# Gathering all 32 columns of a step by GpSimd in the maximum passes of a graph network kernel

## The diff under test

In the maximum passes all 32 columns of a step are gathered. The lists of picked sources, the comparisons, the products with the one-hot matrices, the sums of their parts, and the splitting of the node features into parts at the start of each maximum pass are gone, with the tiles and the semaphores that they used. The sum passes, the adjacency and the scans stay.

```diff
-PICK = 8
-PICKED = [[7, 15], [7]]
...
@@ GpSimd
-            def edge_pass(q, n, slots):
+            def edge_pass(q, n):
...
-                        for s in slots[hf]:
+                        for s in range(HALF):
                             gather(msg[:, hf, s, :], table, idx_stage[:, hf, s:s + 1], q["gathered"][n][hf])
...
@@ SyncE
-                    sp.wait_ge(hot_ready[0], r * 2 + (2 * STEPS + 1) * n + hf + 1)
-                    load_picks(r + 1, hf)
                     store_running(r, hf, q, n)
...
@@ TensorE
-                                for p in range(len(PICKED[hf])):
...
-                                    for t in range(TILES):
-                                        rows = pick_parts[t // SPLIT][:, t % SPLIT, :, :]
-                                        last = pe.matmul(ps_pick[p], hot[:, p, t, :],
-                                                         rows.rearrange("p k f -> p (k f)"),
-                                                         start=(t == 0), stop=(t == TILES - 1))
-                                    last.then_inc(pick_ready[p], 1)
...
@@ VectorE
-                    for v, to in ((agg[:, 0:SPLIT, :], pick_parts[0]), (agg[:, SPLIT:TILES, :], pick_parts[1])):
-                        step(dve.tensor_copy(to[:, :, 0, :], v))
-                        step(dve.tensor_tensor(v, v, to[:, :, 0, :], ALU.subtract))
-                        step(dve.tensor_copy(to[:, :, 1, :], v))
-                        step(dve.tensor_tensor(to[:, :, 2, :], v, to[:, :, 1, :], ALU.subtract))
...
-                                for p in range(1, HALF_PICKS):
-                                    make_hot(p, 0)
-                            for p in range(len(PICKED[hf])):
...
-                                if p == 0:
-                                    make_hot(p, 1 - hf)
-                                dve.tensor_reduce(msg[:, hf, PICKED[hf][p], :],
-                                                  ps_pick[p].rearrange("p (k f) -> p f k", k=PARTS),
-                                                  AX.X, ALU.add).then_inc(pick_read[p], 1)
...
-                        dve.wait_ge(q["gathered"][n][hf], r * (16 * slots[hf]) + 16 * slots[hf])
+                        dve.wait_ge(q["gathered"][n][hf], r * (16 * HALF) + 16 * HALF)
```

More of the change, by code:

```diff
@@ L38 @@
 QUAD = P // DE
-PICK = 8
-PICKS = SLOTS // PICK
-HALF_PICKS = HALF // PICK
-PICKED = [[7, 15], [7]]
-PICK_HALVES = [2, 1]
-SPLIT = 32
 BIG = 3.4028235e38
@@ L171, in build @@
         sample_rows = nc.dram_tensor("sample_rows", (P, SLOTS // ROW), f32, kind="Internal").ap()
-        picked = nc.dram_tensor("picked", (PICKS, P), mybir.dt.int16, kind="Internal").ap()
         starts = nc.dram_tensor("starts", (NPAD + 1,), f32, kind="Internal").ap()
@@ L202, in build @@
                        .rearrange("p (a n t) -> p a n t", t=TILES, n=P))
[L204 to L207, removed]
         part_sum = sb("part_sum", [P, 2, D])
@@ L260, in build @@
         keys_n = inside(x, TILES * TILES, [P, TILES, ROW], i32)
[L261 to L264, removed]
         win_keys = inside(h, SLOTS, [WIN_GROUP, 2, RUN], i32)
@@ L297, in build @@
         ps_eaT = ps[:, 0, :].rearrange("p (q n) -> p q n", n=P)
-        ps_pick = [ps[:, 1, 0:PARTS * D], ps[:, 6, 0:PARTS * D]]
-        ps_pickedT = ps[0:PICKS // 2, 5, 0:2 * P].rearrange("p (v n) -> p v n", n=P)
         ps_edge = ps[:, 2:6, 0:QUAD * D]
@@ L359, in build @@
         edge_used = sem("edge_used")
[L360 to L364, removed]
         root_staged = sem("root_staged")
@@ L464, in _ @@
                 sp.dma_start(norm_p[:, i, :], a[name].unsqueeze(0).to_broadcast([P, D])).then_inc(loaded, 16)
[L466 to L473, removed]
             def store_blocks(first, end):
@@ L524, in _ @@
                     for hf in range(2):
-                        load_picks(0, hf)
                         load_attributes(0, hf)
@@ L534, in _ @@
                             load_attributes(r + 1, hf)
-                    sp.wait_ge(hot_ready[0], 2 * (STEPS - 1) + (2 * STEPS + 1) * n + 1)
-                    load_picks(STEPS - 1, 0)
                     for hf in range(2):
@@ L551, in _ @@
             pool.iota(iota_c[:, :], pattern=[[1, P]], base=0, channel_multiplier=0)
-            pool.iota(node_code[:, :, :], pattern=[[P, TILES], [0, 2]], base=0, channel_multiplier=1)
             pool.iota(win_i[:, :], pattern=[[WIN_GROUP, WIN_COLS]], base=0, channel_multiplier=1)
@@ L610, in _ @@
                 if how == "max":
-                    edge_pass(sets[how], n, [[s for s in range(HALF) if s not in taken] for taken in PICKED])
+                    edge_pass(sets[how], n)
                 else:
                     with pool.If(1 - dense):
-                        edge_pass(sets[how], n, [range(HALF)] * 2)
+                        edge_pass(sets[how], n)
         @block.scalar
@@ L721, in _ @@
             pe.wait_ge(wide_ready, 1)
[L722 to L725, removed]
+            pe.transpose(ps_lastT, wide[:, :], ident[:, :]).then_inc(wideT_ready, 1)
             def turn_keys(g):
@@ L859, in _ @@
             dense_chain = Chain(dve, dense_steps)
-            for s in (drained, edge_used, *pick_read, *sets["sum"]["scanned"], *sets["max"]["scanned"]):
+            for s in (drained, edge_used, *sets["sum"]["scanned"], *sets["max"]["scanned"]):
                 dve.sem_inc(s, 1)
@@ L945, in _ @@
             chain(dve.tensor_copy(first_i[:, :], first_f))
-            chain(dve.tensor_copy(picked_f.rearrange("p v c -> p (v c)"), src[:, PICK - 1:SLOTS:PICK]))
             dve.tensor_copy(wide[:, :], cross.to_broadcast([P, D])).then_inc(wide_ready, 1)
             dve.wait_ge(wideT_ready, 1)
-            dve.tensor_copy(picked_i, ps_pickedT)
             dve.tensor_copy(crossT[:, :], ps_lastT).then_inc(crossT_copied, 1)
@@ L1013, in _ @@
                     dve.wait_ge(starts_made, 1)
-                    dve.wait_ge(picked_stored, 16)
                     dve.memset(x[:, LAST, :], 0.0).then_inc(nodes_found, 1)
@@ L1066, in edge_pass @@
                 op0, op1 = (ALU.mult, ALU.add) if how == "sum" else (ALU.min, ALU.max)
[L1068 to L1077, removed]
                 step(dve.memset(run[:, 1, HALF - 1, :], 0.0))
@@ L1082, in edge_pass @@
                                     ).then_inc(q["idx_ready"][hf], 1)
-                if how == "max":
-                    dve.wait_ge(q["table_stored"], 16 * (n + 1))
-                    for v, to in ((agg[:, 0:SPLIT, :], pick_parts[0]), (agg[:, SPLIT:TILES, :], pick_parts[1])):
-                        step(dve.tensor_copy(to[:, :, 0, :], v))
-                        step(dve.tensor_tensor(v, v, to[:, :, 0, :], ALU.subtract))
-                        step(dve.tensor_copy(to[:, :, 1, :], v))
-                        step(dve.tensor_tensor(to[:, :, 2, :], v, to[:, :, 1, :], ALU.subtract))
-                    dve.wait_ge(pick_loaded[0], 16 * ((STEPS + 1) * n + 1))
-                    for p in reversed(range(HALF_PICKS)):
-                        make_hot(p, 0)
                 with dve.Fori(0, STEPS) as r:
@@ L1095, in edge_pass @@
                     for hf in range(2):
[L1096 to L1101, removed]
-                                for p in range(1, HALF_PICKS):
-                                    make_hot(p, 0)
-                            for p in range(len(PICKED[hf])):
-                                uses = PICK_HALVES[p]
-                                dve.wait_ge(pick_ready[p], r * uses + uses * STEPS * n + hf + 1)
-                                if p == 0:
-                                    make_hot(p, 1 - hf)
-                                dve.tensor_reduce(msg[:, hf, PICKED[hf][p], :],
-                                                  ps_pick[p].rearrange("p (k f) -> p f k", k=PARTS),
-                                                  AX.X, ALU.add).then_inc(pick_read[p], 1)
                         step(dve.tensor_copy(keep_stage[:, hf, :],
                                              keep[:, bass.ds(r * STEP + hf * HALF, HALF)]))
-                        dve.wait_ge(q["gathered"][n][hf], r * (16 * slots[hf]) + 16 * slots[hf])
+                        dve.wait_ge(q["gathered"][n][hf], r * (16 * HALF) + 16 * HALF)
                         dve.tensor_copy(idx_stage[:, hf, :], src[:, bass.ds(r * STEP + STEP + hf * HALF, HALF)]
```

## The computation

```python
def _egnn_conv(x, src, dst, edge_attr, W_msg, W_edge, W_root, b):
    msg = x[src] @ W_msg + edge_attr @ W_edge
    agg = jax.ops.segment_max(msg, dst, num_segments=x.shape[0])
    agg = jnp.where(jnp.isneginf(agg), 0.0, agg)
    return agg + x @ W_root + b
...
c1 = jax.nn.leaky_relu(_egnn_conv(X, src, dst, edge_attr, W1_msg, W1_edge, W1_root, b1))
c2 = jax.nn.leaky_relu(_egnn_conv(c1, src, dst, edge_attr, W2_msg, W2_edge, W2_root, b2))
```

## The kernel as it stood

| | before |
|---|---|
| median of 3 runs | 7389.22 us (7383.36 to 7393.8) |
| profiled execution, its time | 7380.33 us |
| profiled execution, its span | 7378.5 us |
| TensorE matmul busy | 4972.3 us (67%) |
| VectorE busy | 3673.9 us (50%) |
| GpSimd busy | 3729.3 us (51%) |
| mean granted clock of TensorE | 0.818 of full speed |
| GpSimd's share of the chain that ended last | 41% |

### Profiler output for the unedited kernel

One profiled execution on the slowest core, in us unless ns is written; L12 is line 12 of the kernel. 1 busy time (PEld: TensorE's weight loads), 2 busy tenths in 40 slices (PEclk: granted clock), 3 DMA queues, 4 the chain that ended last, 5 costly groups with the idle time before them and its releaser, 6 DMA issues.

```text
span 7378.5 us, 94064 instructions
## 1 busy us (share of the span) xinstructions
PE 4972.3 (67%) x33737; PEld 4036.4 (55%) x33737; DVE 3673.9 (50%) x5899; ACT 885.9 (12%) x1264; POOL 3729.3 (51%) x3139
## 2 busy tenths in 40 slices
PE   1444598979766666666666556666666666639596
PEld 1444598979744444444444344444444444439595
DVE  4777412131255565556565555656565656551413
ACT  1999001010100000000000000000000000000000
POOL 4033000000067777777777777777777777730000
PEclk9855798979678888888888768888888888869697
DMA  1123231313122322233233223322232323223132
GB/s 55 68 73 83 83 136 68 139 48 139 35 70 82 87 85 84 83 86 85 83 85 84 75 65 85 86 82 85 84 87 82 86 82 87 79 77 129 57 128 68
DMA packets 266782, 621.07 MB, mean 84 GB/s; under 512 B 102015, under 2 KB 129887, under 8 KB 266734
## 3 DMA queue, kind: packets, MB, share of 16 engines
q1 hardware_dynamic: 166094, 468.53, 19.2%
q0 software_dynamic: 100640, 151.96, 8.6%
HBM read 415.28 MB, written 205.04 MB: 84 GB/s over the span
## 4 chain that ended last, share of the span: by engine, by line
POOL 41%; PE 19%; issue 14%; DVE 7%; DMA 2%; ACT 1%; POOLq 0%; DVEq 0%; ACTq 0%
POOL edge_and_blocks L558 40%; PE ps L771 16%; PE ps L803 2%; DVE edge_and_blocks L1125 2%; DMA edge_and_blocks<-table,idx_stage 2%; DVE edge_and_blocks L1120 1%; POOL agg_sb L558 1%; PE ps L797 1%; ACT nodeT L680 0%; DVE g_sum L1257 0%; DMA table<-agg_sb 0%; DVE h_sb L1165 0%; DVE tmp_sb L1164 0%; DVE group_var L1167 0%; DVE group_mean L1162 0%
## 5 line engine op out<-in xcount | busy, mean ns | idle before, releaser
L558 POOL DMA_INDIRECT edge_and_blocks<-table,idx_stage x2842 | 3408.3, 1199 | 2288.4 <-DMA table<-agg_sb 1422.9
L771 PE MATMUL ps<-edge_and_blocks 128*128 128x288 bf16 x12005 | 1484.4, 288 | 241.8 <-DVE col L1212 111.8
L831 PE MATMUL ps<-tmp_sb,edge_and_blocks 128*128 128x288 bf16 x9408 | 1530.7, 334 | 125.0 <-DVE edge_and_blocks L1109 82.8
L771 PEld LDWEIGHTS ps<-edge_and_blocks 128*128 128x128 fp8e4 x12005 | 1475.0, 146 | 250.9 <-issue 242.7
L831 PEld LDWEIGHTS ps<-tmp_sb,edge_and_blocks 128*128 128x128 bf16 x9408 | 1061.1, 114 | 572.9 <-issue 161.4
L1125 DVE SCALAR_TENSOR_TENSOR edge_and_blocks<-edge_and_blocks,keep_stage 128x96 f32<-128x96 f32 x3136 | 1007.9, 321 | 110.6
L1073 DVE TENSOR_TENSOR edge_and_blocks<-pick_row,node_code 128x6272 bf16<-128x6272 int16 x298 | 1011.8, 3423 | 87.0 <-DVE edge_and_blocks L1125 57.9
L819 PE MATMUL ps<-ident,edge_and_blocks 128*128 128x128 f32 x784 | 193.6, 393 | 1155.9 <-DMA edge_and_blocks<-edge_tail 1155.9
L1115 DVE COPY idx_stage<-src_sb 128x16 int32 x196 | 36.3, 185 | 1545.8 <-DMA edge_and_blocks<-table,idx_stage 1545.3
L819 PEld LDWEIGHTS ps<-ident,edge_and_blocks 128*128 128x128 f32 x784 | 124.0, 195 | 1215.9 <-issue 787.7
L1048 DVE TENSOR_REDUCE part_sum<-ps 128x96 f32<-128x288 f32 x245 | 112.0, 457 | 1270.2 <-PE ps L771 1270.2
(11 more groups left out here) (206 smaller groups left out, 2302.8 us busy)
## 6 DMA issues: line engine op xcount, KB each, us to landing
edge_and_blocks<-adjacency SPq DMA_DIRECT2D x245, 784.0 KB, 4.3
running<-edge_and_blocks SPq DMA_DIRECT2D x200, 768.0 KB, 4.0
edge_and_blocks<-table,idx_stage POOLq DMA_INDIRECT x2842, 2.4
edge_and_blocks<-in_edge_attr SPq DMA_DIRECT2D x196, 224.0 KB
adjacency<-edge_and_blocks SPq DMA_DIRECT2D x49, 784.0 KB
pick_row<-picked SPq DMA_DIRECT2D x198, 64.0 KB, 3.3
edge_and_blocks<-in_edge_attr SPq DMA_DIRECT2D x196, 30.0 KB
table<-agg_sb SPq DMA_DIRECT2D x2, 2352.0 KB, 10.0
```

Of the source, the lines that this page charges most:

```text
L558: pool.indirect_dma_start(to, None, frm, bass.IndirectOffsetOnAxis(ap=idx, axis=0)).then_inc(done, 16)
L771: last = pe.matmul(ps[:, b, 0:PARTS * D], a_buf[:, buf, :, t], parts[:, t, :, :].rearrange("p k f -> p (k f)"), start=(t == 0), stop=(t == ...
L831: last = pe.matmul(ps_pick[p], hot[:, p, t, :], rows.rearrange("p k f -> p (k f)"), start=(t == 0), stop=(t == TILES - 1))
```

## Measured

The edit saved 4.3% of the run time.

| | before | after |
|---|---|---|
| median of 4 runs each | 7386.29 us (7371.7 to 7393.8) | 7069.97 us (7056.49 to 7074.47) |
| ratio after to before | | 0.9571, 95% interval 0.9551 to 0.9591 |
| profiled execution, span | 7378.5 us | 7068.7 us |
| first maximum pass, from the end of the stage before it to the mend of its first row | 2164 us | 2009 us |

The kernel became 4.3% faster, 316 us. The page of the kernel after: part 1, the engine line of part 4 (the chain that ended last), and three groups of part 5: the gathers, the matmuls of the edge terms, and VectorE's copy that waits for the gathered rows. Columns of part 5: count | busy, mean ns | idle before, its releaser.

The account below looks back on a forecast made before the run. The prediction took GpSimd's issuing of gathers to set the pace in the maximum passes. It summed 7389 - 330 (steps) - 20 (pass starts) + 5 (clock) = 7044 us and predicted 7042 us, range 7005 to 7090.

Parts of the forecast that it names:

- The three added gathers: In each step of the maximum passes, three more gathers at 1.25 us each would add 3.75 us.
- The holds: In maximum passes, VectorE's comparisons stall three gathers, 7.1 us a step; removal also saves 10 us at each pass start.
- How a hold ends: In each step of the maximum passes, three long gathers begin during a one-hot comparison of VectorE and end as it ends.
- The rival: In maximum passes, long gathers are GpSimd's or the queue's own rhythm and stay: 368 us more, 7757 us; chance of slower 0.04.
- 5 us for a lower TensorE clock: At the start of stages after the maximum passes, TensorE, nearly idle before, may run at its lower clock: some 5 us.

## Review

### Why the prediction was right

The forecast was 7042 us with a range from 7005 to 7090 us; the kernel took 7069.97 us, down from 7386.29 us, and the mechanism was the one forecast. That the time lies so close owes something to luck: the prediction left out a cost of 47 us, which alone would have brought it to 7089 us, the edge of its range, and three small misses the other way offset part of it.

- **The main cause.** In the kernel before, each step of a maximum pass had three gathers that took 3.0 to 3.7 us in place of 0.94 us, each held by one of VectorE's three comparisons, which read two inputs from SBUF. Over the kernel these holds, with those at the start of the passes, were 3408.3 us of gathers minus 2842 x 0.945 us, 723 us. With the comparisons cut to a 49th of their elements, and all products, reductions and 29 gathers left in place, the kernel took 6688.45 us in place of 7391.74 us. With the comparisons kept beside 32 gathers it took 7787.56 us. The change removes 723 us of holds and adds 294 gathers of 1.25 us, 367 us.
- **The three added gathers, 3.75 us a step.** Right: a gather and its gap kept 0.94 + 0.30 us, with the gathers back to back.
- **The holds, 7.1 us a step and 10 us at the start of a pass.** The mechanism was right, and the size nearly: 98 x 7.1 + 20 = 716 us forecast, 723 us found. The steps have 7.12 us each, as forecast. The start of a pass, where the splitting of the features into parts and two comparisons hold gathers, has 13.7 us in place of 10, which makes the 7 us.
- **How a hold ends.** The prediction read each long gather as ending when its comparison ends. By the trace it ends 0.8 us later: of the two comparisons that run back to back from 3501.32 us, the second ends at 3508.08 and its gather at 3508.89. The sum used the measured lengths of the gathers, so this cost it nothing. It also named the int16 comparison as the cause and float32 additions as harmless; float32 subtractions with both inputs in SBUF hold a gather as well, to 2.23 us.
- **The rival, by which the long gathers were the queue's own rhythm and would stay (7757 us).** Refuted: not one gather above 1.04 us is left, and with comparisons of the same length that read one input from PSUM the kernel took 7074.15 us.
- **5 us for a lower TensorE clock in the stages behind the passes.** Not seen. The mean granted clock within the first pass fell from 0.84 to 0.59 of full speed, but from the last gather of the first pass to the first of the second it was 0.50 in both kernels, and the stages between took 79.7 us after 80.7 us before. Behind the second pass the kernel after took 934 us and the kernel before 926; that is not the clock, since the run with short comparisons, with all its products, took 934 us there and the run that compares with PSUM, without them, 925.
- **The term that was missing, 47 us.** The sum took GpSimd's gap between two gathers to be 0.30 us everywhere, since the kernel before showed no other. With 32 gathers a step it is about 2.1 us after every 112th, 26 times, 47 us in all. With one gather a step fewer these gaps were gone, and the kernel was 169 us faster where the gathers left out account for 122. They are a measured cost of the new pattern; what GpSimd waits for in them was not found. The miss is 28 us and not 47, because the holds were 7 us larger than forecast, the 5 us for the clock did not come, and the kernel before took 7386 us where the sum began at 7389. The 4 us that are left are less than the spread of the runs, 7056 to 7074 us.

With the measured holds, no clock cost and 294 gathers of 1.25 us more, the sum without gaps would have been 7386 - 723 + 367 = 7030 us; with the gaps it is 7077 us, against 7070 measured.

The window of the first maximum pass after (us of the stretch, then busy us and instructions of PE, PEld, DVE, ACT and POOL, granted clock, DMA share, GB/s) shows GpSimd at its limit although its busy share is three quarters only, since 0.30 of each 1.25 us is not counted as busy:

```profile
2143.00:4000.00 1857.00, 582.42 (x1238) 319.36 (x1238) 665.49 (x1748) 88.86 (x229) 1386.41 (x1469) 0.59 0.33 91
```

### What to carry to other kernels

Before handing work from a busy engine to others, look at what that work does to the engine it relieves: three of 32 gathers were taken off GpSimd here, 3.75 us a step, and VectorE's comparisons for them held it for 7.1 us. In a timeline, an instruction of an otherwise constant length that is long only beside one kind of instruction of another engine, and ends a constant time after it, is being held; price it by its excess, and test it by shortening the other instruction alone. Where VectorE must work beside GpSimd's gathers, try an input from PSUM in place of the second one from SBUF: in the one run that did so the holds were gone, and VectorE had the time for it (3.49 us for half the elements).

### What the runs showed of the hardware

- A gather of 128 rows of 96 floats takes GpSimd 0.94 us and 0.30 us before the next, 1.25 us in all. A step's worth could be issued back to back with no growing lag: VectorE's copy behind the last gather of a half came 20.0 us after that of the half before, again and again.
- A held gather ends about 0.8 us after the VectorE instruction that held it (0.81 to 0.84 us for all 298 of the kernel before that a comparison held), nearly a whole gather later, and not at once. An exception is the second gather of each pass, 4.10 and 4.19 us: it was held through a subtraction and the cast behind it, and ended 0.1 us after the cast.
- What counts is what VectorE runs when the gather begins. In the kernel before, 195 comparisons began while an unheld gather was already under way, and none of these gathers took more than 1.02 us.
- Not every VectorE instruction on SBUF holds it. At the start of a pass in the kernel before (rows of VectorE and GpSimd from the timeline), float32 subtractions with two inputs in SBUF held a gather to 2.23 us, while the casts of the same size, with one input, left it at 0.94:

```profile
2082.29 1.86 DVE L1087 TENSOR_TENSOR agg_sb<-agg_sb 128x1632 f32<-128x1632 f32 x1
2082.74 2.23 POOL L558 DMA_INDIRECT edge_and_blocks<-table,idx_stage  x1 [0.30 <-issue]
2084.18 1.85 DVE L1088 CAST agg_sb<-agg_sb 128x1632 bf16<-128x1632 f32 x1
2085.27 0.94 POOL L558 DMA_INDIRECT edge_and_blocks<-table,idx_stage  x1 [0.30 <-issue]
```

- Yet two inputs are not the only way to hold it. A cast with one input that ran at twice the pace, 128x3072 in 1.76 us, held the first gather of each pass, to 1.77 and 1.64 us. No experiment took this apart:

```profile
2070.03 1.76 DVE L1086 CAST tmp_sb<-agg_sb 128x3072 bf16<-128x3072 f32 x1 [6.48 <-DMA table<-agg_sb]
2070.93 1.77 POOL L558 DMA_INDIRECT edge_and_blocks<-table,idx_stage  x1 [1399.39 <-DMA table<-agg_sb]
```

- The scan's instructions have two inputs in SBUF as well, but last 0.32 us each; gathers beside them stay at 0.94 to 1.04 us.
- TensorE, left with the edge terms alone, ran them at a mean granted clock of 0.59, between its levels of 1.2 and 2.4 GHz: the matmuls of 128x384 took 805 ns in place of 498. Of these 1568 matmuls, 1182 lie at a granted clock of 0.5 and take 873 ns, 187 lie at 1.0 and take 486. Nobody waited for them.
- Two halves of 16 gathers bring a gap of about 2.1 us after every 112 gathers; 15 and 15, 16 and 15, and 14 and 15 do not.
